# Another order of steps for two interleaved contexts and a routing stream

**Profiler page.** One profiled execution on the slowest core, in us unless ns is written; L12 is line 12 of the kernel. 1 busy time (PEld: TensorE's weight loads), 2 busy tenths in 40 slices (PEclk: granted clock), 3 DMA queues, 4 the chain that ended last, 5 costly groups with the idle time before them and its releaser, 6 DMA issues. The chain is left out here.

```text
span 1159.0 us, 18384 instructions
## 1 busy us (share of the span) xinstructions
PE 818.3 (71%) x6591; PEld 676.5 (58%) x6591; DVE 690.3 (60%) x1526; ACT 452.9 (39%) x1030; POOL 304.3 (26%) x374
## 2 busy tenths in 40 slices
PE   7675587289986389896399887289311599999940
PEld 6564466167765277674277765267210588999940
DVE  3587296967587966677876488867404233333415
ACT  1220244644544654544554544644100243444420
POOL 1443310020500020600020600020673344555510
PEclk9787698589898599998589888589655799999985
DMA  8531000000010000100000100000005886222217
GB/s 286 169 127 32 31 22 1 1 1 2 22 44 1 0 1 2 36 29 2 0 1 2 43 1 2 0 1 1 22 22 169 268 271 194 74 71 72 69 34 250
DMA packets 54773, 68.88 MB, mean 59 GB/s; under 512 B 9570, under 2 KB 46594, under 8 KB 54414
## 3 DMA queue, kind: packets, MB, share of 16 engines
q1 hardware_dynamic: 37468, 46.10, 12.2%
q0 software_dynamic: 6576, 13.79, 4.0%
q10 hardware_dynamic: 10642, 7.83, 2.2%
HBM read 50.69 MB, written 17.36 MB: 59 GB/s over the span
## 5 line engine op out<-in xcount | busy, mean ns | idle before, releaser
L1089 POOL TENSOR_TENSOR t_var<-t_mv,eps 99x3 f32<-99x3 f32 x32 | 6.2, 194 | 556.0 <-DVE t_mv L847 555.6
L1277 PE MATMUL ps<-t_xt,attn_w 128*128 128x296 f32 x384 | 111.1, 442 | 4.6 <-DVE t_region L855 3.5
L1617 PE MATMUL ps<-mxt,mw 128*128 128x128 f32 x832 | 103.8, 279 | 0.0
L1617 PEld LDWEIGHTS ps<-mxt,mw 128*128 128x128 f32 x832 | 99.6, 196 | 0.1
L1630 PE MATMUL ps<-ew,mht 128*128 x416 | 98.3, 380 | 0.8 <-ACT mht L1655 0.8
L1277 PEld LDWEIGHTS ps<-t_xt,attn_w 128*128 128x128 f32 x384 | 76.4, 205 | 32.0 <-issue 6.0
L1155 ACT ACTIVATE t_xh<-t_h,t_shift,t_rstd 99x256 f32<-99x256 f32 x72 | 38.0, 590 | 109.9 <-POOL t_shift L1096 109.9
L1630 PEld LDWEIGHTS ps<-ew,mht 128*128 128x128 f32 x416 | 75.1, 190 | 9.1 <-issue 1.0
L1357 PEld LDWEIGHTS ps<-t_v,t_pt 111*64 111x64 f32 (+1 forms) x1536 | 71.2, 125 | 11.8 <-issue 6.2
L1655 ACT ACTIVATE mht<-ps,tile_b 128x128 f32<-128x128 f32 x208 | 59.3, 369 | 46.7 <-PE ps L1617 46.6
L1357 PE MATMUL ps<-t_v,t_pt 111*64 111x51 f32 (+3 forms) x1536 | 76.9, 214 | 0.6
(11 more groups left out here) (218 smaller groups left out, 1818.4 us busy)
## 6 DMA issues: line engine op xcount, KB each, us to landing
ew<-in_W SPq DMA_DIRECT2D x32, 512.0 KB, 4.7
x<-in_x SPq DMA_DIRECT2D x6, 1152.0 KB, 8.3
t_h_in<-tokens_d SPq DMA_DIRECT2D x8, 297.0 KB
base_d<-t_qf SPq DMA_DIRECT2D x8, 297.0 KB
xn_d<-t_xh SPq DMA_DIRECT2D x8, 297.0 KB
base<-base_d SPq DMA_DIRECT2D x1, 2376.0 KB
ew<-weighted_d SPq DMA_DIRECT2D x8, 297.0 KB
ew<-weighted_d ACTq DMA_DIRECT2D x8, 297.0 KB
```

The lines of the kernel that those rows point to most:

```text
L1277: mm = t.matmul(c.ps[:, bank, 0:NT], w[:, which, i, P * f:P * f + P], c.xt[:, i, 0:NT], start=(i == 0), stop=(i == 1))
L1617: mm = t.matmul(c.ps[:, 1, P * m:P * m + P], c.w1[:, f, P * m:P * m + P], c.xt[:, f, :], start=(f == 0), stop=(f == 1))
```

**Starting point.**

- median of 3 runs: 1156.76 us (1155.6 to 1159.92)
- profiled execution: 1161.45 us, span 1159.0 us
- PE busy: 818.3 us (71%)
- DVE busy: 690.3 us (60%)
- ACT busy: 452.9 us (39%)
- POOL busy: 304.3 us (26%), 374 instructions

**Reference program.**

```python
h = tokens(x)
h = h + attn0(layernorm(h))
h = h + ffn(layernorm(h))            # 8-bit activations, ternary weights, depthwise conv of 3, silu
h = h + attn1(layernorm(h))
xt = layernorm(h)
probs = softmax(xt @ Wr + br)        # 16 experts
w, idx = top_k(probs, 2); w = w / sum(w)
y = sum over the 2 choices of w * (gelu(xt @ W1[e] + b1[e]) @ W2[e] + b2[e])
h = h + xt + y
```

**Patch.** Only the strings in `ORDER` change; each engine executes the same steps as before, and the sequence within each stream is kept. Cut to the GpSimd strings and the last two rows of the VectorE strings (the strings of ScalarE and TensorE and the other rows of VectorE have letters exchanged in many places too):

```diff
 ORDER = {
     "vector": (
...
-        "ababbbaaabbbaaabbaacbbaabcaccbbbabaaababbbabababaabbaabbacbabaaabaababaaacbbcbacaaabaaabbbaabbba"
-        "acbbabbaaababbbaccbccccccccb"),
+        "ababbbaaabbbaaabbaacbbaabcaccbbbabaaababbbabbaabaabaabbcabbabaaabaababaaacbbccbaaaabaaacbbbaabbb"
+        "aabbabbaaababbbaccbccccccccb"),
     "gpsimd": (
-        "ababbbababaababbaaaabababaaabbbbababababbbababbbaaabbaaabaabbabababaabaaabbabbbaabbccaacccccaccc"
-        "cccccccccccccbcccccccccbcccccccccc"),
+        "ababbbbaabaababaabaaabaababababbbbababbbbabaabbbbabaaaaabaababbabaaabbabaabbbabaaccbccccbcccaccc"
+        "cccccccccccccccccccccacaccbbcccccc"),
```

More of the change, by code:

```diff
@@ L92 @@
-        "acbbabbaaababbbaccbccccccccb"),
+        "abbbabbbbaaabaabaababbbaaabbbaaabbaabbaababbbabaaababbbabbabbabaabbaabababaabbabbbaaaaaabaaaabbb"
+        "aaabbbaabbaabbaaaabaabbbabbaaabaaaaaabbbbbbbbbaaabbbaaabbbaabbaabbbaaaababbbabaaabaabababbaaabba"
+        "babaabbabaaabbbbbbabbbbaaabbbaaabbaabbaabbbbabbaaaababbabbbbbbbaaaaaaaaabbbaaabbbaaabbaabbaababb"
+        "babaaababbabaabaabaabaaababababbaabaaabbbbbbababbbaabbbaaabbaabbaababbbabaaababacbbababbbbaaaaba"
+        "ababbbaaabbbaaabbaacbbaabcaccbbbabaaababbbabbaabaabaabbcabbabaaabaababaaacbbccbaaaabaaacbbbaabbb"
@@ L93 @@
+        "aabbabbaaababbbaccbccccccccb"),
     "gpsimd": (
-        "ababbbababaababbaaaabababaaabbbbababababbbababbbaaabbaaabaabbabababaabaaabbabbbaabbccaacccccaccc"
-        "cccccccccccccbcccccccccbcccccccccc"),
+        "ababbbbaabaababaabaaabaababababbbbababbbbabaabbbbabaaaaabaababbabaaabbabaabbbabaaccbccccbcccaccc"
+        "cccccccccccccccccccccacaccbbcccccc"),
     "scalar": (
-        "ababbbbabaaababababbaabbbaaabbbaaabbaabababbbbaabbabbabbaabaabaaaabbbbaaaabbaaaabbabaabbaaabbbaa"
-        "abaabbabbaabaaaabbaabbbbbbaabbaaabbbaaabbbababbabaabababaaaabbaabbababaaabbabbbbaabbbaabababbbaa"
@@ L99 @@
-        "bbabaabbbaaabbbabababaabbbababbaabbaaaaabbaabbabaabbbaaabbbaaabbaabababbbabaaabbaaaabbaaaabbbbaa"
-        "aaababaabbbbbbbbabaabbbaaabbbaaabbaababbabaabaabaabbabbbaabbacbaabbbaaabbbaaabbaabababbbbaabaabb"
-        "baaaabbbaabaaaaaaababaabbabbbbaaaababbaaabbbaabbbabbaabcbb"),
-    "tensor": (
[L103 to L109, removed]
+        "ababbabbabaabababbabaabbbaaabbbaaabbaabababbbbaabbaabbbbaabaabaaaabbbbababbaaaaaabaababbaaabbbaa"
@@ new lines @@
+        "abbaababbaaabaaabaabbbbbbbaabbaaabbbaaabbbaaabbbbabaababaaaabbaabaabbbaaabbabbbbaaaabaabbabbbbba"
+        "babbaabbbaaabbbabbaabaabbbabbbababaabaaaabaabbbaaabbbaaabbbaaabbaabababbbaabaabaabaabbaaaabbbbaa"
+        "aaababaabbbbbbbbbaaabbbaaabbbaaabbaababbabaabaabbcabbaababababbaabbbaaabbbaaabbaabababbbbaabbaab"
+        "abaaabbbabaaaaaaaababaabbbbabbaaaaabbbaaabbbaabbbabbaabcbb"),
+    "tensor": (
+        "abaabbbbbbaaabbaaabababbabababbaaabbbaababbabaababbabaababbabaababaabbbbabaabbabaabaaabbbabbaaba"
+        "abbbbabaaaaaababaabbaaabbbaaabbabaababbabaaababaaabababbbbabaabaaaabaabbaabbbbbbabbababaabbabaab"
+        "bbaaabbabaababbabababbbababaaabababbaaaaabbbbbababaabbaaaababbabbaaaababbbbbbababbabbabaaabbbaab"
+        "abbabaababbbababbbababaaaababbabbbbabbabbabaaaaaaaabababbaababbaaabbbaababbabaababbabaababbabaab"
+        "abaabbbbbaaaaababbaabaaaabaabbababaaaababbbbbabbabbabbbaaabbbaababbabaababbabaababbabaababaabbab"
+        "aabbbabaabaabbabaabaabbbbaababbaaabbbaababbabaababbabaababbabaababaabbbbbaaababaaaabbabababaabac"
+        "abaaaaabababababaaabbbaabbabbbaaaabbabaababbabaababbababbbbababbcb"),
```

**Effect.** New time over old: 0.9619, so faster.

The changed kernel takes 1114.46 us (median of 4 runs, 1111.69 to 1116.11), the kernel before beside it 1157.05 us; the ratio is 0.9619 (95% interval 0.9597 to 0.9641), a gain of 42.6 us by the medians. The profiled execution took 1111.69 us, with a span of 1109.3 us.

What follows compares the result with a forecast made beforehand. GpSimd bounds the tower's end by the place of its steps, not its work; the last scatters end at 837.3 against 873.8, 36.5 us all on the path, experts' part untouched: 1121 us, between 1114 and 1132 us.

Steps and rivals of the forecast that it cites:

- The forecast end of the tower: GpSimd, tower's end: 33 scatters ahead of a's last norm, b's norm about 824.3, last six end 837.3, 36.5 us gained.
- small slips in the middle of the tower: Middle of the tower, where all engines' orders shift a little: may eat a microsecond or two of the gain.
- A delay that the prediction put in front: GpSimd, tower's end: scatters hold b's last layer norm until 845.99, though its mean and variance were done at 824.3: 21.7 us.
- The way to no gain: Scatters beside busy engines take twice as long, 33 hold a's norm and both attentions' ends some 40 us: 1160 us.

**Why the gain came out larger than predicted.**

**The main cause.** GpSimd was the engine that ended the tower. Behind a's last layer norm it had 40 of its 42 tag scatters still to issue, at 1.28 to 1.29 us each, after having sat idle for 31.98 us ahead of that norm, with destinations for 16 more scatters ready since the start of that wait and for 34 from 800 us on. VectorE's timeline of the kernel before, where it finished them:

```profile
778.75 0.18 DVE L268 TENSOR_TENSOR dest<-route_red,spare 99x18 uint32<-99x18 f32 x1
...
800.09 0.18 DVE L268 TENSOR_TENSOR dest<-route_red,spare 99x18 uint32<-99x18 f32 x1
```

The change issues 33 scatters ahead of that norm, most of them beside the attention. The stretch from a's last norm to the experts' first step fell from 64.19 to 28.95 us. That is the price of the 31 scatters that left it, 31 x 1.29 = 40.0 us, less the 4.9 us for which GpSimd now waits within it (0.45, 1.47, 1.70 and 1.29 us; it waited for nothing there before): 35.1 us, and 35.24 were measured. With GpSimd's and VectorE's strings changed at the end of the tower alone, the kernel took 1125.06 us against 1157.85 us, 32.8 us of the 42.6.

**The forecast end of the tower: right in its mechanism, 1 us off in its size.** The prediction had this end 36.5 us shorter: scatters from about 766 us on that are done just ahead of a's norm, b's norm at 824.3, the last six scatters from 829.6. With GpSimd's and VectorE's strings changed at the end of the tower alone, the first scatter started at 765.52, b's norm at 824.46, and the first of the last six scatters at 830.83. The difference of 1.2 us has three parts. b's norm came 0.16 us later than forecast; the scatter started 0.33 us behind the end of its destinations, for which the forecast had no term; and 0.75 us is a collision. The ranks of the second batch were there at 828.75, but just ahead of their use VectorE writes two tag weights (a tensor_tensor each, 99x3), and these took 1.64 us there, until 829.63, where they took 0.23 us in the kernel before. GpSimd's `finish`, a tensor_tensor of 99x768, had started 0.25 us ahead of them. The timeline of the kernel with the whole change shows the same:

```profile
817.95 1.80 POOL L1107 TENSOR_TENSOR t_qf<-t_h,t_xh 99x768 f32<-99x768 f32 x1 [1.70 <-ACT t_xh L1155]
818.01 0.18 DVE L256 RECIPROCAL route_red<-route_red 99x3 f32<-99x3 f32 x1
818.22 1.63 DVE L258 TENSOR_TENSOR tags<-route_m,route_red 99x3 f32<-99x3 f32 x2
```

VectorE's pair ends at 819.85, as GpSimd's step does at 819.75. The Trainium skill, SBUF — State Buffer, section "Who interferes with whom", says that a VectorE instruction with two SBUF inputs contends with a GpSimd instruction that reads SBUF, and that the shared port pair is an exclusive lock; these rows agree, with 1.63 us beside 1.80.

A second collision took 0.9 us that the forecast did not have. Four scatters now stand between b's project1 norm and b's bias addition on GpSimd, so that the addition falls whole into VectorE's key spreading (775 us in the kernel before). The spreading took 3.10 us before and 4.00 us in both kernels with the new ends, and from b's project1 norm to a's last norm it was 46.35 us before and 47.27 and 47.28 us in these two. In the kernel that changes GpSimd's string alone, with 24 scatters behind both bias additions, the spreading took 3.10 us and the stretch 46.36 us. So it is the place of the bias addition, and not the scatters beside the attention, that goes with the 0.9 us.

**The step that failed: that small slips in the middle of the tower, where all engines' orders shift a little, may eat a microsecond or two.** The sign was wrong. The letters exchanged ahead of the end of the tower pay: alone, with the old ends of GpSimd's and VectorE's strings, they took the kernel to 1151.08 us against 1157.85, and added to the new ends they took it from 1125.06 to 1114.46 us, so 7 to 11 us. In the traces, the time between b's last norms of the second and the third group of images fell from 175.73 to 169.43 us, and that from the tower's first norm to b's last norm of the second group from 336.04 to 332.04 us. The prediction looked only at the end of the tower and took the rest to be worth about nothing. Added to the end's 32.8 us it makes the measured 42.6 us. That is 6.5 us below the predicted 1121 us and at the very edge of the range from 1114 us; by the ratio, 0.9619 x 1156.76 = 1112.7 us, it lies just outside.

What in these letters pays isn't settled by a run. The traces of the stretch between the second and the third group show three things. VectorE's key spreading, 16 instructions, took 12.6 us before and 10.6 after, and the eight additions of the rotation 6.3 and 5.6 us, for the same instructions: 2.7 us less, which fits shorter collisions with GpSimd but is argued from the rows alone. a's first norm of the third group stood behind b's `finish` on GpSimd (from 472.49 us on, 1.82 us long) and now follows a's last norm directly, 1.70 us after its start and not 3.28. And TensorE was busy for 132.65 us in place of 135.97, at a granted clock of 0.87 in place of 0.85, which can be an effect of the shorter waits as well as a cause.

**A delay that the prediction put in front, and that cost nothing by itself.** It named b's last layer norm, held back for 21.7 us by the scatters ahead of it. With the norm moved ahead of 35 scatters, and GpSimd's idle time left empty, the kernel took 1158.09 us against 1157.85 (ratio 1.0011, interval 0.9997 to 1.0025), since the same scatters followed. What counts is how many scatters are left: with GpSimd's string alone changed, 26 scatters ahead of a's norm in place of 33, and b's norm as prompt as with the new ends of both strings, the kernel took 1132.03 us, and not 1125.06.

**The way to no gain did not come about.** The prediction feared scatters of twice the length beside busy engines. Beside the attention, between 772.8 and 803.5 us of the changed kernel, 23 of the 24 were 0.98 to 1.00 us with 0.30 us between, and the longest was 1.06 us. Over the kernel the 48 scatters took 47.9 us, a mean of 998 ns.

**What to carry to other kernels.**

Where an engine ends a phase with a long train of small issues, count the train (pieces times pitch) behind the last step that others wait for, and look for idle time of that engine ahead of it: moving pieces there pays their pitch each, less the waits that come to light behind them (here 40.0 us less 4.9), while moving the awaited step ahead of the train, alone, pays nothing as long as the train is last. When a train is moved, move what feeds it too: here VectorE computes the first destinations some 13 us earlier. And when a change to an order touches a whole kernel, measure the parts that look like noise: with the same letters one stretch of some 170 us repeated to 0.04 us from kernel to kernel, and what looked like noise was worth a sixth to a quarter of the gain.

**What the hardware showed.**

- In a train, an indirect scatter kept GpSimd for 0.98 us, with 0.30 us between two, beside a busy VectorE and TensorE (772.8 to 803.5 us of the changed kernel) as with both idle (862 to 873 us of the kernel before). Single ones took longer: the first of each kernel 1.23 us, and one 1.43 us in the kernel with only the ends of GpSimd's and VectorE's strings changed.
- VectorE lost more to GpSimd's tensor_tensors than GpSimd's scatters lost to VectorE: two small VectorE instructions beside a large GpSimd tensor_tensor grew from 0.23 us to 1.63 us. The same instruction group of VectorE (key spreading, four parts) took 1.89 us for one context and 4.00 us for the other in the changed kernel:

```profile
763.78 4.00 DVE L868 TENSOR_SCALAR t_region<-t_region,head_mask 128x592 f32<-128x592 f32 x4 [5.58 <-ACT t_region L1169]
...
773.60 1.89 DVE L868 TENSOR_SCALAR t_region<-t_region,head_mask 128x592 f32<-128x592 f32 x4 [0.85 <-ACT t_region L1169]
```

The slow one overlaps GpSimd's bias addition (765.18 to 767.00), the quick one has only scatters beside it. The difference of 2.1 us is close to the addition's 1.82 us. In the kernel before, where only the last 1.5 us of the addition lay beside the spreading, it took 3.10 us, 1.3 us over the 1.84 us of the quick one.
